# First block's bias and residual moved into the feed-forward's PSUM bank, a 128-row first layer, and attention scores released by halves

## The chip, the cores and the metric

The kernel runs on one core of one Trainium2 chip. That core has five engines with a queue of instructions each: TensorE (PE in the profile, its weight loads PEld), VectorE (DVE), ScalarE (ACT), GpSimd (POOL) and SyncE (SP), which here only issues DMAs. Each engine works through its queue in order; they meet at semaphores. The metric is the device time of one execution in microseconds. GpSimd and the DMA engines cannot reach PSUM, the memory that TensorE's products land in; VectorE and ScalarE can.

## The reference

The input is 16 sequences of 256 tokens with 128 channels, 4096 tokens in all, in float32. Four blocks follow one another, each on the layer-normed stream x and added to it:

```python
x = x + attn_a(layernorm(x), ...)      # block A, the one that the change touches most
x = x + ffn(layernorm(x), ...)         # 8 experts, each token goes to its best one
x = x + attn_b(layernorm(x), ...)      # causal attention, 16 heads of 8
x = x + ffn(layernorm(x), ...)

def attn_a(x):
    x1 = layer_norm(x + cumprod(cos(x in heads of 8)), gamma1, beta1)
    q  = cumprod(cos(x1[..., :16]))
    h  = relu(q @ w1.T + b1)           # 16 -> 512
    f  = h @ w2.T + b2                 # 512 -> 128
    return layer_norm(x1 + f, gamma2, beta2)

def attn_b(x):
    scores = relu(q @ k.T) * R_hat     # R_hat: a table by distance, one row per head
    return softmax(causal(scores) / sqrt(8)) @ v, then @ Wo + bo
```

## The kernel before, in words

The program is one launch with phases: a setup block, block A, routing, the first experts, the attention's projections, the attention, its output, routing again, the second experts. The first three and the attention matter here.

**Setup (lines 1463 to 1521).** ScalarE issues the eight loads of x; SyncE issues thirteen small loads, the transposed first weight `w1T` (16 rows by 512) first and `v` last; VectorE and GpSimd fill constants. The block ends for all engines together, when the last of them, SyncE, has issued its last small load.

**Block A (lines 77 to 392).** The 32 token tiles are worked in eight chunks of four tiles (NCH = 8, CT = 4), so a chunk is 128 partitions by 512 columns. Each engine has a list of stages with lags (`in_steps`), and in step s it runs each of them for chunk s minus the lag, in the order of the list. A step of this kind is called a chunk stage below. What links them:

- VectorE's `products_of_q` (L212) makes q of a chunk. TensorE's `turn_q` (L346) transposes it, ScalarE's `q_turned` (L308) copies it to `qT` (16 partitions by 512). Behind that copy in ScalarE's queue stand the cosines of the next chunk, which VectorE's `products_of_y` (L178, L184) and the statistics of the middle norm wait for; then GpSimd's `power("mid")` (L238), ScalarE's `normed("mid")` (L331), VectorE's `x1_of` (L193 to L205), ScalarE's `cosines_of_q`, and the next `products_of_q`. That is a loop through four engines with one turn per chunk stage.
- TensorE's `ffn` multiplies `w1T` by `qT` (L357: four products of 16 rows, 128 columns of weights and 512 moving columns) into two alternating banks, ScalarE's `hidden` (L316) applies bias and ReLU, and sixteen products (L366) sum the second layer into `ffn_bank[c % 2]`. In the profile each float32 product is two instructions, so L357 counts 8 and L366 32 per chunk. The last quarter of L366 waits for the fourth `hidden`, which stands behind `normed("mid")` on ScalarE. The routing logits of an older chunk (L382) run ahead of that quarter.
- GpSimd's `x1_and_b2` (L253) adds b2 to x1; VectorE's `norm_out` (L219) adds that to the feed-forward's bank and writes `t2`, takes the statistics (L150), GpSimd's `power("out")` makes the scale, and ScalarE's `normed("out")` (L331) normalizes from `t2`. GpSimd's `scale_out` (L257) multiplies by gamma2. In GpSimd's list `scale_out` stands ahead of `power("mid")`.

**Attention (lines 977 to 1236).** 96 units of 1024 score columns run in a loop of 12. Per sequence there are two units of tile 0 (eight heads by 128 keys) and four of tile 1 (four heads by 256 keys). Scores go to two alternating pairs of banks. TensorE's `scores` (L1073, or L1081 and L1086), ScalarE's ReLU for tile 1 (L1215), VectorE's `weigh` (L1158 and L1163, or four instructions of L1171), GpSimd's shift (L1204), TensorE's `turn` four units later (L1098), ScalarE's exp (L1224), TensorE's `average` (L1118). Before it writes the scores of unit g, TensorE waits until `weigh` of unit g - 2 is done with the bank pair:

```python
if not first(g, 2):
    pe.wait_ge(weighted_done, g - 1)
```

`turn` already has a wait of its own for each half of its eight transposes.

## Time and profile before

| | |
|---|---|
| median of 3 runs | 782.79 us (780.35 to 785.07) |
| the profiled execution | 781.54 us, of which the span of the core is 779.6 us |
| busy share of the span | PE 71%, PEld 59%, DVE 61%, ACT 49%, POOL 62% |
| mean granted TensorE clock | 0.842 of full speed |
| block A | about 16 to 177 us of the span |
| attention | about 365 to 596 us of the span |

The shares are means over phases with different limits, so each phase has to be read by itself. A row of the timeline gives start and length in us, engine, line, operation, out<-in with shapes, the number of instructions, and in brackets how long the engine stood idle before it and what ended that. The granted clock is a share of 2.4 GHz: 0.50 is the lower level, 1.2 GHz. The lengths of matmuls hold some of their pipeline, so the time that a run of n of them takes is read from start to start.

### The profile page before, as it was taken

To read this page: it belongs to the slowest core of one execution; us is meant where nothing else is said; L and a number is where in the kernel's file an instruction comes from. 1 tells how busy PE (TensorE), PEld (TensorE's weight loads), DVE (VectorE), ACT (ScalarE), POOL (GpSimd) and SP (SyncE) were. 2 spreads that over 40 slices of the span, in tenths; PEclk is the share of its full clock that TensorE was granted. 3 is DMA by queue.
4 is the path that set the end of the run, shared out by engine and by line. 5 is a ranking of instruction groups with operands and counts; after the bars stand their busy time and mean duration, and the time that the engine had idled before them with its cause. 6 is when DMAs were issued, how large, how long until landed. Compare 5 with 4: busy or idle time off the path is not lost. (4 is left out here: it accounts for less than half of the span.)

```text
span 779.6 us, 17067 instructions
## 1 busy us (share of the span) xinstructions
PE 550.6 (71%) x5170; PEld 461.2 (59%) x5171; DVE 474.3 (61%) x1724; ACT 381.4 (49%) x693; POOL 486.8 (62%) x497
## 2 busy tenths in 40 slices
PE   0089899940009999376899999999998830079993
PEld 0046555630009999254688888888886820079992
DVE  0468888428914444487688888787884960034451
ACT  1367777534032323066687888878785210022230
POOL 3548776323764556656787878878785617735663
PEclk9997766565559999699799999999999855579997
DMA  9992000000232332448423233232300002333320
GB/s 242 288 292 79 0 2 1 0 0 27 101 109 87 97 92 76 110 133 262 128 80 119 77 106 99 89 112 79 109 27 2 1 0 102 108 94 92 99 87 8
DMA packets 58276, 70.50 MB, mean 90 GB/s; under 512 B 6485, under 2 KB 50778, under 8 KB 55936
## 3 DMA queue, kind: packets, MB, share of 16 engines
q1 hardware_dynamic: 48448, 55.33, 24.7%
q0 software_dynamic: 5568, 12.63, 4.7%
q10 hardware_dynamic: 4224, 2.10, 1.0%
q8 instruction: 17, 0.28, 0.1%
q14 instruction: 19, 0.16, 0.1%
HBM read 38.50 MB, written 30.09 MB: 88 GB/s over the span
## 5 line engine op out<-in xcount | busy, mean ns | idle before, releaser
L1204 POOL TENSOR_TENSOR t_weighted<-t_weighted,t_top 128x1024 f32<-128x1024 f32 x96 | 180.5, 1894 | 40.4 <-DVE t_top L1163 25.6
L637 ACT ACTIVATE e_hidT<-e_hid_bank 128x512 f32<-128x512 f32 x78 | 46.6, 597 | 175.0 <-PE e_hid_bank L719 175.0
L1224 ACT ACTIVATE t_probs<-t_turned 128x512 f32<-128x512 f32 x192 | 104.2, 598 | 10.8 <-PE t_turned L1098 10.8
L1098 PE MATMUL t_turned<-ident,t_weighted 128*128 128x128 f32 x768 | 103.2, 278 | 2.6 <-ACT t_probs L1224 2.6
L711 PE MATMUL e_xT_bank<-ident,e_xt 128*128 128x128 f32 x78 | 22.8, 292 | 105.3 <-DMA e_xt<-slots 102.9
L541 POOL DMA_INDIRECT slots<-routed,slot x64 | 63.6, 994 | 51.5 <-DVE slot L496 32.6
L1171 DVE CUSTOM_DVE_ANT_0 t_weighted<-t_score,table 128x256 f32<-128x256 f32 x256 | 92.8, 421 | 4.5 <-PE t_turned L1098 4.4
L1098 PEld LDWEIGHTS t_turned<-ident,t_weighted 128*128 128x128 f32 x768 | 86.6, 143 | 6.2 <-issue 4.0
L719 PE MATMUL e_hid_bank<-e_xT,e_up_w 128*128 128x128 f32 x624 | 87.1, 284 | 0.1
L729 PE MATMUL e_y_bank<-w,e_hidT 128*128 x624 | 82.7, 276 | 0.2
L719 PEld LDWEIGHTS e_hid_bank<-e_xT,e_up_w 128*128 128x128 f32 x624 | 78.4, 197 | 2.3 <-issue 0.5
L1215 ACT ACTIVATE t_score<-t_score 128x1024 f32<-128x1024 f32 x64 | 64.5, 1008 | 25.0 <-PE t_score L1086 24.4
L729 PEld LDWEIGHTS e_y_bank<-w,e_hidT 128*128 128x128 f32 x624 | 76.0, 192 | 0.6 <-issue 0.6
L711 PEld LDWEIGHTS e_xT_bank<-ident,e_xt 128*128 128x128 f32 x78 | 11.5, 147 | 108.3 <-DMA e_xt<-slots 104.6
L676 DVE COPY e_up_w<-w 128x512 f32 x78 | 33.3, 427 | 49.2 <-PE e_hid_bank L719 30.2
L665 DVE COPY e_xT<-e_xT_bank 128x128 f32<-128x128 f32 x78 | 22.1, 284 | 58.0 <-PE e_xT_bank L711 58.0
L366 PEld LDWEIGHTS a_ffn_bank<-w2T,a_hT 128*128 128x128 f32 x256 | 46.0, 280 | 11.5 <-issue 8.4
L649 POOL DMA_INDIRECT out<-e_yt,e_number x39 | 39.5, 1014 | 21.0 <-issue 21.0
L649 POOL DMA_INDIRECT expert_out<-e_yt,e_number x39 | 39.8, 1020 | 20.3 <-issue 20.3
L1118 PE MATMUL t_ctxT_bank<-t_probs,values 128*9 128x128 f32 x1536 | 51.8, 276 | 0.2 <-ACT t_probs L1224 0.2
L357 PE MATMUL a_h_bank<-a_qT,w1T 16*128 16x512 f32 x64 | 49.7, 933 | 2.3 <-ACT a_qT L308 1.3
L366 PE MATMUL a_ffn_bank<-w2T,a_hT 128*128 128x128 f32 x256 | 48.7, 371 | 0.0
(197 smaller groups left out, 1122.0 us busy)
## 6 DMA issues: line engine op xcount, KB each, us to landing
slots<-blank SPq DMA_DIRECT2D x2, 5011.5 KB, 32.7
e_xt<-slots SPq DMA_DIRECT2D x78, 128.5 KB, 2.1
qs<-query_parts SPq DMA_DIRECT2D x48, 192.0 KB
ks<-key_parts SPq DMA_DIRECT2D x48, 192.0 KB
query_parts<-p_split_q SPq DMA_DIRECT2D x16, 192.0 KB, 2.8
key_parts<-p_split_k SPq DMA_DIRECT2D x16, 192.0 KB, 3.6
values<-v_ones SPq DMA_DIRECT2D x16, 144.0 KB, 2.1
x<-in_L_attn_a_x ACTq DMA_DIRECT2D x8, 256.0 KB, 7.9
```

The source lines that it names most:

```text
L357: nc.tensor.matmul(h_bank[f % 2][:, :], const["w1T"][:, f * P:(f + 1) * P], qT[:, :], start=True, stop=True).then_inc(h_psum, 1)
L366: last = nc.tensor.matmul(ffn_bank[c % 2][:, k * C:(k + 1) * C], hT[:, f, k * P:(k + 1) * P], const["w2T"][:, f, :], start=(f == 0 and k = ...
L541: nc.gpsimd.indirect_dma_start(out=slots_dram[:, :], out_offset=bass.IndirectOffsetOnAxis(ap=const["slot"][:, t:t + 1], axis=0), in_=route ...
L649: nc.gpsimd.indirect_dma_start(out=y_dram[:, :], out_offset=bass.IndirectOffsetOnAxis(ap=number[:, u:u + 1], axis=0), in_=yt[:, u, :], in_ ...
L719: last = nc.tensor.matmul(hid_bank[u % 2][:, k * P:(k + 1) * P], up_w[u % 2][:, k * P:(k + 1) * P], xT[:, u % 2, :], start=True, stop=True)
L729: last = nc.tensor.matmul(y_bank[u % 2][:, 0:C], hidT[:, u % 2, k * P:(k + 1) * P], w["w2"][:, bass.ds(e * (NHC * C) + k * C, C)], start=( ...
L1098: last = nc.tensor.transpose(turned_bank[half][:, j * P:(j + 1) * P], weighted[u % W][:, (half * 4 + j) * P:(half * 4 + j + 1) * P], const ...
L1118: last = nc.tensor.matmul(ctxT_bank[k * GAP:k * GAP + HD + 1, h // PER * P:(h // PER + 1) * P], values[b][:, (j * NH + h) * (HD + 1):(j * ...
L1171: last = nc.vector.tensor_tensor_reduce(out=weighted[u % W][:, own], in0=score_banks[u % 2][:, own], in1=table[:, head + k, SEQ - keys:SEQ ...
L1204: nc.gpsimd.tensor_tensor(view, view, tops[u % W][:, 0:heads].unsqueeze(2).broadcast_to((P, heads, (tile + 1) * P)), ALU.subtract).then_in ...
L1215: nc.scalar.activation(score_banks[u % 2][:, :], score_banks[u % 2][:, :], ACT.Relu).then_inc(relu_done, 1)
L1224: nc.scalar.activation(probs[u % 4][:, half * 512:(half + 1) * 512], turned_bank[half][:, :], ACT.Exp).then_inc(exped, 1)
```

## The change

In block A, `x1_and_b2` goes from GpSimd to TensorE. It writes b2 to the chunk's bank with a product of a new constant `row_0` (ones in row 0, zero elsewhere) and the b2 row, repeated for four tiles, and adds the four tiles of x1 with identity products; the feed-forward's products then add to that. It is issued ahead of `turn_q`. VectorE's addition in `norm_out` is gone; statistics and the norm read the bank itself. `w1T` and `qT` get 128 rows, of which 112 are zero: they are cleared by a memset on VectorE, which SyncE's small loads wait for, and by one on GpSimd. In the attention, `weigh` of tile 1 signals twice, after each half of its heads, and `scores` waits for each half by itself.

```diff
-        qT = sb("qT", [NQ, CT * P])
+        qT = sb("qT", [P, CT * P])
@@ block A, VectorE
             def norm_out(c):
-                step = Steps(dve, steps["z2"], c, 3)
+                step = Steps(dve, steps["z2"], c, 2)
                 dve.wait_ge(ffn_psum, c + 1)
-                dve.wait_ge(x1b_ready, c + 1)
-                step(nc.vector.tensor_tensor(part(t2, c), ffn_bank[c % 2][:, :], part(t1, c), ALU.add))
-                stats_of("out", t2, c, step)
+                stats_of("out", ffn_bank[c % 2], c, step)
@@ block A, GpSimd
-            def x1_and_b2(c):
-                pool.wait_ge(x1_ready, c + 1)
-                nc.gpsimd.tensor_tensor(tiles(t1, c), tiles(y, c), each_tile("b2"), ALU.add).then_inc(x1b_ready, 1)
+            nc.gpsimd.memset(qT[:, :], 0.0)
             in_steps(((power("out"), 3), (x_and_beta2, 0), (scale_out, 3), (power("mid"), 1), (power("in"), 0),
-                      (power("moe"), 3), (angles_of_y, 0), (x1_and_b2, 1)))
+                      (power("moe"), 3), (angles_of_y, 0)))
@@ block A, ScalarE
-                nc.scalar.copy(qT[:, :], qT_bank[0:NQ, :]).then_inc(qT_sbuf, 1)
+                if c == 0:
+                    act.wait_ge(blank_runs, 1)
+                nc.scalar.copy(qT[0:NQ, :], qT_bank[0:NQ, :]).then_inc(qT_sbuf, 1)
...
-                        to, of = part(dst, c, k), part(src, c, k)
+                        to = part(dst, c, k)
+                        of = part(src, c, k) if n != "out" else ffn_bank[c % 2][:, k * C:(k + 1) * C]
@@ block A, TensorE
+            def x1_and_b2(c):
+                if c >= 2:
+                    pe.wait_ge(normed_out, c - 1)
+                nc.tensor.matmul(ffn_bank[c % 2][:, :], const["row_0"][:, :],
+                                 const["b2"][:, :].unsqueeze(1).broadcast_to((P, CT, C)),
+                                 start=True, stop=False, skip_group_check=True)
+                pe.wait_ge(x1_ready, c + 1)
+                for k in range(CT):
+                    nc.tensor.matmul(ffn_bank[c % 2][:, k * C:(k + 1) * C], const["ident"][:, :], part(y, c, k),
+                                     start=False, stop=False, skip_group_check=True)
+
             def turn_q(c):
+                if c == 0:
+                    pe.wait_ge(loads, SMALL_LOADS)
+                x1_and_b2(c)
                 pe.wait_ge(q_ready, c + 1)
...
-                if c >= 2:
-                    pe.wait_ge(steps["z2"], 3 * (c - 2) + 1)
...
-                                                const["w2T"][:, f, :], start=(f == 0 and k == 0), stop=(f == NFC - 1),
+                                                const["w2T"][:, f, :], start=False, stop=(f == NFC - 1),
@@ attention, TensorE
-                if not first(g, 2):
-                    pe.wait_ge(weighted_done, g - 1)
-                elif u == 1:
+                if first(g, 2) and u == 1:
                     pe.wait_ge(places["v_sbuf"], NCH)
                 if tile == 0:
                     for k in range(heads):
+                        if k % (heads // 2) == 0 and not first(g, 2):
+                            pe.wait_ge(weighted_done, g * 2 + (2 * k // heads - 3))
...
                 for half in range(2):
...
+                    if not first(g, 2):
+                        pe.wait_ge(weighted_done, g * 2 + (half - 3))
@@ attention, VectorE, tile 1
-                last.then_inc(weighted_done, 1)
+                    if k % (heads // 2) == heads // 2 - 1:
+                        last.then_inc(weighted_done, 1)
@@ setup
-            w1T=sb("w1T", [NQ, FFN]), ...
+            w1T=sb("w1T", [P, FFN]), ...
+            sp.wait_ge(w1_blank, 1)
-            small = [(const["w1T"][:, :], ins["L0_attn_a_w1"]),
+            small = [(const["w1T"][0:NQ, :], ins["L0_attn_a_w1"]),
+            nc.vector.memset(const["w1T"][:, :], 0.0).then_inc(w1_blank, 1)
             nc.vector.memset(blank[:, 0:2 * C], 0.0)
+            nc.gpsimd.memset(const["row_0"][:, :], 0.0)
...
+            nc.gpsimd.memset(const["row_0"][0:1, :], 1.0)
```

For tile 0, `weigh` now adds two to `weighted_done` at once, and the other waits on it count in twos.

## Rows read from the trace of the kernel before

**Rows 1.** Page, part 2: granted TensorE clock in tenths, 40 slices of 19.5 us.

```profile
PEclk9997766565559999699799999999999855579997
```

**Rows 2.** Windows, three chunk stages: us, busy by engine (instructions), clock, DMA share, GB/s.

```profile
67.16:81.64 14.48, 11.51 (x56) 8.07 (x56) 12.17 (x52) 11.78 (x29) 11.97 (x15) 0.88 0.00 1
...
81.64:97.45 15.81, 14.49 (x56) 9.03 (x57) 13.18 (x52) 12.00 (x29) 11.42 (x15) 0.68 0.00 1
...
97.45:113.60 16.15, 14.58 (x57) 9.55 (x57) 13.83 (x52) 12.72 (x31) 13.24 (x16) 0.68 0.00 1
```

**Rows 3.** Windows of 1 us, stage from 113.60, columns as above.

```profile
118.00:119.00 1.00, 1.00 (x3) 0.55 (x2) 1.00 (x4) 0.07 (x1) 0.94 (x1) 0.50 0.00 0
...
125.00:126.00 1.00, 1.00 (x6) 1.00 (x6) 0.54 (x1) 1.00 (x4) 0.93 (x1) 0.50 0.00 0
...
128.00:129.00 1.00, 1.00 (x10) 1.00 (x10) 0.26 (x1) 0.97 (x5) 0.92 (x2) 1.00 0.00 0
```

**Rows 4.** Timeline, stage from 67.16: start, length, engine, line, operation [idle before].

```profile
68.82 1.98 PE L357 MATMUL a_h_bank<-a_qT,w1T 16*128 16x512 f32 x4
...
74.87 1.02 POOL L238 TENSOR_TENSOR a_rstd_mid<-a_vare_mid,minus_half 128x4 f32<-128x4 f32 x1 [0.18 <-DVE a_vare_mid L159]
...
81.64 0.61 PE L346 MATMUL a_qT_bank<-ident,a_ang 128*16 128x128 f32 x4 [2.01 <-DVE a_ang L212]
```

**Rows 5.** Timeline, stage from 113.60, TensorE and POOL.

```profile
113.60 0.73 PE L346 MATMUL a_qT_bank<-ident,a_ang 128*16 128x128 f32 x4 [1.09 <-DVE a_ang L212]
...
115.11 7.19 PE L357 MATMUL a_h_bank<-a_qT,w1T 16*128 16x512 f32 x8
...
121.22 1.26 POOL L257 TENSOR_TENSOR y<-y,gamma 128x512 f32<-128x512 f32 x1 [2.29 <-ACT y L331]
...
122.23 5.49 PE L366 MATMUL a_ffn_bank<-w2T,a_hT 128*128 128x128 f32 x24
...
122.45 1.02 POOL L238 TENSOR_TENSOR a_rstd_mid<-a_vare_mid,minus_half 128x4 f32<-128x4 f32 x1
...
128.37 1.14 PE L366 MATMUL a_ffn_bank<-w2T,a_hT 128*128 128x128 f32 x8
```

**Rows 6.** Timeline: L202 in an earlier stage, then the end of block A.

```profile
110.25 0.20 DVE L202 TENSOR_SCALAR a_turns<-a_ang 128x64 f32<-128x64 f32 x1
...
141.83 1.27 POOL L253 TENSOR_TENSOR t<-y,b 128x512 f32<-128x512 f32 x1 [1.39 <-DVE y L194]
...
142.01 1.14 DVE L202 TENSOR_SCALAR a_turns<-a_ang 128x64 f32<-128x64 f32 x1
...
147.17 7.19 PE L357 MATMUL a_h_bank<-a_qT,w1T 16*128 16x512 f32 x8
...
154.29 4.85 PE L366 MATMUL a_ffn_bank<-w2T,a_hT 128*128 128x128 f32 x24
...
160.96 0.69 DVE L219 TENSOR_TENSOR t<-a_ffn_bank,t 128x512 f32<-128x512 f32 x1 [4.10 <-PE a_ffn_bank L366]
```

**Rows 7.** Timeline, setup and first chunk.

```profile
0.81 0.41 SPq L1485 DMA_DIRECT2D w1T<-in_L_attn_a_w  x1
...
0.93 0.27 DVE L1490 MEMSET blank<- 128x256 f32 x1 [0.79 <-PEq L1530]
...
15.70 1.26 POOL L249 TENSOR_TENSOR xb<-x,beta 128x512 f32<-128x512 f32 x1 [3.52 <-DMA v<-in_L_attn_b_v]
```

**Rows 8.** Waits of TensorE in attention: who for whom, total us, times, longest us.

```profile
PE t_score L1081 <- DVE t_top L1171: 8.4, 16, 1.6
```

**Rows 9.** Timeline of attention.

```profile
402.26 0.91 PEld L1098 LDWEIGHTS t_turned<-ident,t_weighted 128*128 128x128 f32 x8
...
402.91 0.42 DVE L1171 CUSTOM_DVE_ANT_0 t_weighted<-t_score,table 128x256 f32<-128x256 f32 x1
...
403.74 0.28 PE L1081 MATMUL t_score<-after,ident 128*128 128x256 bf16 x1 [0.33 <-DVE t_top L1171]
...
404.08 0.27 PE L1081 MATMUL t_score<-after,ident 128*128 128x256 bf16 x1
```

More of the change, by code:

```diff
@@ L106, in block_a @@
         cos_q = sem("cos_q")
-        x1b_ready = sem("x1b_ready")
         xb_ready = sem("xb_ready")
@@ L148, in stats_of @@
                 for k in range(CT):
-                    of = part(src, c, k) if src is not routed else routed[:, c * CT + k, C:2 * C]
+                    if src is routed:
+                        of = routed[:, c * CT + k, C:2 * C]
+                    elif n == "out":
+                        of = src[:, k * C:(k + 1) * C]
+                    else:
+                        of = part(src, c, k)
                     last = nc.vector.bn_stats(stats[n][:, k, :], of)
@@ L351, in ffn @@
                 pe.wait_ge(qT_sbuf, c + 1)
-                if c == 0:
-                    pe.wait_ge(loads, SMALL_LOADS)
                 for f in range(NFC):
@@ L1160, in weigh @@
                         in0=score_banks[u % 2][:, :].rearrange("p (h k) -> p h k", h=heads), scalar=RELU_FLOOR,
-                        in1=near_table[:, head:head + heads, :], op0=ALU.max, op1=ALU.mult).then_inc(weighted_done, 1)
-                    dve.wait_ge(weighted_done, g + 1)
+                        in1=near_table[:, head:head + heads, :], op0=ALU.max, op1=ALU.mult).then_inc(weighted_done, 2)
+                    dve.wait_ge(weighted_done, g * 2 + 2)
                     nc.vector.tensor_reduce(tops[u % W][:, 0:heads], weighted[u % W][:, :].rearrange(
@@ L1202, in shift @@
                 else:
-                    pool.wait_ge(weighted_done, g + 1)
+                    pool.wait_ge(weighted_done, g * 2 + 2)
                 nc.gpsimd.tensor_tensor(view, view, tops[u % W][:, 0:heads].unsqueeze(2).broadcast_to(
@@ L1374, in program @@
         const = dict(
-            ident=sb("ident", [P, P]), before=sb("before", [P, P], BF16), ones=sb("ones", [P, P], BF16),
+            ident=sb("ident", [P, P]), row_0=sb("row_0", [P, P]),
+            before=sb("before", [P, P], BF16), ones=sb("ones", [P, P], BF16),
             zero=sb("zero", [P, NE * NT]), order=sb("order", [P, NE]), tileno=sb("tileno", [P, SLOT_TILES]),
@@ L1381, in program @@
             wq=sb("wq", [P, C]), wk=sb("wk", [P, C]), wv=sb("wv", [P, C]), wo=sb("wo", [P, C]),
-            w1T=sb("w1T", [NQ, FFN]), w2T=sb("w2T", [P, NFC, C]), b1=sb("b1", [P, NFC]))
+            w1T=sb("w1T", [P, FFN]), w2T=sb("w2T", [P, NFC, C]), b1=sb("b1", [P, NFC]))
         rows = {"b2": "L0_attn_a_b2", "gamma1": "L0_attn_a_gamma1", "beta1": "L0_attn_a_beta1",
@@ L1465, in setup @@
         pool_made = stack.enter_context(nc.semaphore("pool_made"))
+        w1_blank = stack.enter_context(nc.semaphore("w1_blank"))
         block = stack.enter_context(nc.Block())
```

## The prediction, made before the changed kernel was run

> **What bounds the kernel now.** I read the page's clock line first. Through block A it stands at 7, 6, 5, then 5, 6, while experts and most of the attention run at 9 [rows 1]. So I cut block A by its chunk stages, from one `turn_q` to the next. They all do the same work, yet one takes 14.48 us at a mean clock of 0.88 and the next two 15.81 and 16.15 us at 0.68 [rows 2]. TensorE is busy for 11.5 to 14.6 us of each: nearly full, but not the limit by itself.
>
> Inside the stage from 113.60 the order is plain: the 16-row products of L357 fill 115.1 to 122.3, the 128-row ones of L366 follow [rows 5]. TensorE is busy without a gap through both. While it ran L357 the clock stood at 0.50, the lower level of 1.2 GHz; it still stood there at 125, after L366 had begun, and was 1.00, 2.4 GHz, at 128, with L366 and logits behind it and no idle time [rows 3, 5]. At the high level four instructions of L357 take 1.98 us, 0.50 each; at the low one eight take 7.19, 0.90 each. L366 takes 1.14 for eight at the high level, 0.14 each, and 5.49 for 24 at the low one, 0.23 each [rows 4, 5].
>
> What does this slowness delay? Not the loop directly: its links are VectorE, ScalarE, GpSimd and one transpose. But `hidden` waits for L357, `normed("out")` stands behind `hidden` on ScalarE, `scale_out` waits for that and stands ahead of `power("mid")` on GpSimd, and `power("mid")` is in the loop. In the fast stage `scale_out` starts 6.3 us after the stage and `power("mid")` 7.7 us [rows 2, 4]; in the slow one 7.6 and 8.85 us [rows 5]. That is how a cold TensorE costs 1.1 us of loop.
>
> In the attention TensorE works through its queue nearly without idle time; the one wait that returns is that of the scores for VectorE's last L1171: 16 times, 8.4 us in all, one of them 1.6 us [rows 8].
>
> **The change part by part.** The sum is made against the profiled execution, 781.5 us, a span of 779.6 and 1.9 around it. It lies 1.25 us under the median of the runs, 782.8, and that is added at the end.
>
> *Setup, +0.6.* SyncE's first small load left at 0.81. Now it waits for a memset of 512 columns, queued first on VectorE; 256 columns took 0.27 from 0.93 on [rows 7], so it is over near 1.45 and SyncE starts up to 0.7 us late. SyncE is the last to leave the setup, and GpSimd waits for its last load, `v`, until 15.70 [rows 7], so the delay reaches everything. The bounds are 0 (if the queue's later loads catch up) and 0.7. GpSimd's new memsets stand in that 3.5 us wait and in the setup that it leaves early: nothing. If that cover went they would cost under 1 us.
>
> *The stages of block A, -3.3.* What goes: GpSimd's L253, 1.27, and VectorE's L219, 0.69 [rows 6]. Both have idle time after them, and neither is in the loop, so their removal by itself gives nothing, with one exception. At 142 L253 ran beside VectorE's L202, which took 1.14 us instead of the 0.2 that it takes elsewhere [rows 6]: 0.9 back. The Trainium skill (SBUF, State Buffer, section Who interferes with whom) says that VectorE's two-port modes and GpSimd lock each other out of a shared port pair; the row agrees. What the 128 rows give: I take it that L357 then holds the clock as L366 does, since full-height products are what ran before each rise. Then the stages from 81.64 and 113.60 get the fast stage's order. Their gains are 15.81 - 14.48 = 1.3 and 8.85 - 7.7 = 1.1. The stage from 97.45 loses its time elsewhere; I promise nothing from it. Bounds: -5 (four slow stages at 14.5) and 0.
>
> What is added: `x1_and_b2`, in TensorE's queue between the last L366 of the older chunk and `turn_q`, which is in the loop. b2 is a product of 512 columns, two instructions, and x1 four of 128, eight instructions. By the rows of like shape this is 2 x 0.50 + 8 x 0.14 = 2.1 us at the high level and 2 x 0.90 + 8 x 0.23 = 3.6 at the low one. Its waits are early: `normed_out` of two chunks before, and x1, ready some 3 us before q. TensorE stood idle for 2.01 us ahead of `turn_q` in the fast stage [rows 4], 1.09 in the slow one [rows 5]. So at the high level it fits into the idle time to 0.1 us, and I cost it at nothing; at the low level it would put 1.6 to 2.5 us into the loop per stage. `turn_q`, `turn_xn` and all of `ffn` stand behind it. Statistics and norm from PSUM: no row shows these shapes, but L219, with one operand in PSUM, takes 0.69 [rows 6] and the all-SBUF L193 of the same shape equally 0.69, so I take 0, within 0.1 per instruction either way; both have slack until `hidden`.
>
> *The end of block A, -4.5.* After the last `turn_q` nothing overlaps, and TensorE is the chain. L357 runs from 147.17, L366's 24 from 154.29 to 159.1, logits and the last eight to 160.96, then L219, 0.69, and the statistics at 161.65 [rows 6]. At the high level: eight L357 at 0.5 and about 0.5 of waiting for ScalarE give 151.7; 24 L366 at 0.14 give 155.1; logits and the last quarter as before 1.8, 156.9; no L219. That is 4.7 less. If L366 stays cold, 24 at 0.23, it is 2.7 less. I take 4.5.
>
> *Attention, -4.8.* The wait before the scores was 0.33 us [rows 9], and TensorE's own second half of the scores starts 0.34 after the first [rows 9]. VectorE's third L1171 begins 0.69 after the first, so the first half is free 0.69 before the whole. TensorE can therefore start at once, and the second half arrives as VectorE finishes. A gain of 0.3 to 0.34 in 15 of 16 places is 4.8. Bounds: all 8.4, and 0 if the time is lost to the next wait. The second wait per unit could cost something: `turn` has such a wait in the middle of its eight weight loads, and they run through in 0.91 us, 0.11 each, without a gap [rows 9]. I take nothing, at most 0.1 for each of 96 units.
>
> Sum: 0.6 - 3.3 - 4.5 - 4.8 = -12.0, so 769.5 against the profiled execution and 771 against the median.
>
> **The rivals.** *The clock stays as it is.* The 112 added rows are zeros and may not count. The Trainium skill (TensorE: Matmul & The Clock Gate, Part 1) has the gate follow how busy the engine has been and says nothing of rows; by that the height changes nothing. Against it stands a TensorE without idle time that stays at 0.50 through L357 and rises behind L366 [rows 3, 5]. Then 2.4 of the 3.3 and all of the end but L219's 0.7 are gone, and `x1_and_b2`, at the high level since it follows L366, overruns the 1.09 of idle time by 1.0 in five stages, +5: 0.6 - 0.9 - 0.7 + 5 - 4.8 = -0.8, 782. Chance 0.12.
>
> *x1_and_b2 holds up turn_q* (the slower side). It runs at the low level, 3.6 us against 1.09 of idle time, +2.5 in five stages. This decides wherever the older chunk's last L366 ends less than 3.6 us before q is ready. For it: in the fast stage TensorE also idles ahead of that last quarter, and a longer idle time could take the clock down just there. Against it: `x1_and_b2` itself fills the idle time, and at 128 the clock was up. 0.6 - 0.9 - 0.7 + 12.5 - 4.8 = +6.7, 789.5. Chance 0.09.
>
> *The attention gives nothing.* TensorE's early half lands in a later wait, for GpSimd or ScalarE. Against it: those have idle time of their own and TensorE shows no other repeated wait [rows 8]. 771 + 4.8 = 776. Chance 0.17.
>
> **How the numbers follow.** The forecast has 0.60, its own range 765 to 776; 0.02 is left for what I haven't seen. What counts as a difference is 0.5%, 3.9 us. Faster is the forecast, the third rival and a little of the first: 0.78. Same is most of the first, 0.13. Slower is the second, 0.09. The range 763 to 780 adds the attention's larger bound below and reaches toward the first rival above; about 0.18 is left out, nearly all of it above.
>
> **What would show it.** Right: a clock of 0.9 or more over chunk stages of about 14.5 us, L357 at 0.5 per instruction, `scale_out` over before `power("mid")` in each, the last statistics some 5 us nearer to the last `turn_q`; in the attention the wait of L1081 for L1171 under 0.2 us and groups of six units 0.3 shorter. Wrong: L357 at 0.9 (first rival); no idle time ahead of `turn_q` and q waiting for it (second); an unchanged attention with a new releaser ahead of L1098 or L1118 (third). Setup later by more than 0.7 us would be a term that I missed.

## The result: 773.7 us, and the profile after

The changed kernel takes 773.68 us (median of 10 runs, 769.9 to 778.6) against 781.3 before (10 runs, 780.0 to 785.1): a ratio of 0.9911, 95% interval 0.9882 to 0.994. The profiled execution took 773.5, its span 771.6 (before 779.6), its mean clock 0.869 (before 0.842).

The clock line of the page, as in [rows 1]:

```profile
PEclk9998999965559999699799999999999755589997
```

Block A now stands at 8 and 9 instead of 5 to 7. But it is hardly shorter. From the first `turn_q` to the last there are seven stages; they took 107.5 us before and take 109.5 now. The windows of three of them (stretch and its length in us; busy time of PE, PEld, DVE, ACT and POOL, with the number of instructions; granted clock; DMA share and GB/s):

```profile
70.82:86.22 15.40, 11.44 (x67) 8.11 (x66) 10.92 (x41) 11.57 (x28) 9.62 (x13) 1.00 0.00 1
86.22:102.48 16.26, 14.32 (x67) 9.82 (x68) 13.12 (x59) 12.10 (x29) 10.33 (x13) 0.79 0.00 1
102.48:116.54 14.06, 11.38 (x68) 8.05 (x65) 9.81 (x43) 10.75 (x26) 9.16 (x13) 1.00 0.00 0
```

The first has a clock of 1.00 and still takes 15.4 us, where the stage of 14.48 before had 0.88 [rows 2]: length and clock don't go together.

Where the time went in the two profiled spans:

| part | before | after | difference | predicted |
|---|---|---|---|---|
| start to first `turn_q` | 37.46 | 37.49 | 0.0 | +0.6 |
| first to last `turn_q` | 107.45 | 109.52 | +2.1 | -3.3 |
| last `turn_q` to the first routing product | 35.46 | 29.74 | -5.7 | -4.5 |
| to the first score (routing, experts, projections) | 184.24 | 183.33 | -0.9 | 0 |
| first score to first output product | 232.0 | 227.2 | -4.8 | -4.8 |
| to the second routing product | 38.65 | 40.25 | +1.6 | 0 |

These are single executions. The halves alone, an experiment below whose setup and block A are those of before, differ from before by +1.5, +1.3 and -0.9 us in the first three rows; so +2.1 says that the stages gained nothing, and hardly how much they lost.

Two things eat the stages' gain. First, the sum stands in front of `turn_q`. TensorE in the stage from 86.22 (start, length, engine, line, operation, idle before); L378 is the second layer, L348 the product of b2, L353 the four identity products, L362 `turn_q`:

```profile
98.06 1.97 PE L378 MATMUL a_ffn_bank<-w2T,a_hT 128*128 128x128 f32 x8 [1.71 <-ACT a_hT L317]
99.83 1.91 PE L348 MATMUL a_ffn_bank<-b,row 128*128 128x512 f32 x2
101.53 1.10 PE L353 MATMUL a_ffn_bank<-y,ident 128*128 128x128 f32 x8
102.48 0.60 PE L362 MATMUL a_qT_bank<-ident,a_ang 128*16 128x128 f32 x4
```

and VectorE's q of that chunk:

```profile
100.76 0.42 DVE L216 TENSOR_TENSOR_SCAN a_ang<-a_runs_q,a_begins_q 128x64 f32<-128x64 f32 x1 [0.89 <-ACT a_begins_q L277]
```

q was ready at 101.18 and was turned at 102.48, 1.3 us late. The last quarter and b2 ran at the low level, after 1.71 us of idle time. In three stages the turn is 1.3, 1.3 and 2.2 us late, in the other four 0.05.

Second, VectorE's scan L182, in the loop, takes 2.0 to 2.3 us in three of the seven stages, where it took 1.22 to 1.23 in every stage before. In one of them GpSimd's add of beta2, L251, began 0.04 us ahead of it (the first line of either fence); in the next stage it did not run beside it (the second line):

```profile
89.00 2.31 DVE L182 TENSOR_TENSOR_SCAN t<-a_runs_y,a_begins_y 128x512 f32<-128x512 f32 x1 [1.36 <-ACT a_begins_y L277]
...
105.26 1.23 DVE L182 TENSOR_TENSOR_SCAN t<-a_runs_y,a_begins_y 128x512 f32<-128x512 f32 x1 [2.60 <-ACT a_begins_y L277]
```

```profile
88.96 1.27 POOL L251 TENSOR_TENSOR xb<-x,beta 128x512 f32<-128x512 f32 x1
...
103.98 1.27 POOL L251 TENSOR_TENSOR xb<-x,beta 128x512 f32<-128x512 f32 x1
```

In the next stage the late turn delays the scan by itself, the add is over at 105.25, and the scan has its 1.23. So the two losses take turns. Before, `norm_out`'s add stood ahead of the variance that GpSimd's `power("out")` waits for. GpSimd waited for it even with `x1_and_b2` to run first, 1.18 us in the stage of [rows 5]; that wait put off the add of beta2 to the end of the scan (117.68 and 117.73):

```profile
115.80 1.02 POOL L238 TENSOR_TENSOR a_rstd_out<-a_vare_out,minus_half 128x4 f32<-128x4 f32 x1 [1.18 <-DVE a_vare_out L159]
...
116.51 1.22 DVE L178 TENSOR_TENSOR_SCAN t<-a_runs_y,a_begins_y 128x512 f32<-128x512 f32 x1 [0.78 <-ACT a_begins_y L278]
...
117.68 1.26 POOL L249 TENSOR_TENSOR xb<-x,beta 128x512 f32<-128x512 f32 x1
```

(In the kernel before; L178 and L249 are its scan and its add of beta2.)

After the last `turn_q` TensorE runs at the high level (L371 is the first layer), against 7.19, 4.85 and L219 at 160.96 in [rows 6]:

```profile
148.71 3.86 PE L371 MATMUL a_h_bank<-a_qT,w1T 128*128 128x512 f32 x8
152.41 2.84 PE L378 MATMUL a_ffn_bank<-w2T,a_hT 128*128 128x128 f32 x24
```

In the attention the 16 waits of [rows 8], 8.4 us, have become a single one of 0.5 us at the start. The halves now start one by one (L1094; 0.34 us apart in [rows 9]), 0.53 apart where the second is held up:

```profile
PE t_score L1094 <- DVE t_top L1184: 0.5, 1, 0.5
```

```profile
411.72 0.27 PE L1094 MATMUL t_score<-after,ident 128*128 128x256 bf16 x1
...
412.25 0.28 PE L1094 MATMUL t_score<-after,ident 128*128 128x256 bf16 x1
```

### The profile page after: what moved, and what is told of

The parts are those of the page before. It is cut to its first block and busy times, and to the rows that moved or that the text cites. A ratio compares the mean times of both kernels' runs of the same rounds, so it can differ in the third digit from the quotient of the medians.

```text
span 771.6 us, 17356 instructions
## 1 busy us (share of the span) xinstructions
PE 543.5 (70%) x5250; PEld 458.1 (59%) x5251; DVE 468.4 (61%) x1717; ACT 378.5 (49%) x693; POOL 475.6 (62%) x492
## 5 line engine op out<-in xcount | busy, mean ns | idle before, releaser
L1111 PE MATMUL t_turned<-ident,t_weighted 128*128 128x128 f32 x768 | 104.9, 280 | 3.2 <-ACT t_probs L1238 3.2
L1229 ACT ACTIVATE t_score<-t_score 128x1024 f32<-128x1024 f32 x64 | 65.1, 1017 | 21.6 <-PE t_score L1099 20.1
L1099 PE MATMUL t_score<-ks,qs 72*128 72x256 bf16 x256 | 48.1, 279 | 0.0
L695 DVE TENSOR_TENSOR e_yt<-e_y_bank,e_xt 128x128 f32<-128x128 f32 x78 | 22.8, 292 | 35.9 <-PE e_y_bank L741 35.6
L378 PE MATMUL a_ffn_bank<-w2T,a_hT 128*128 128x128 f32 x256 | 34.0, 289 | 14.3 <-ACT a_hT L317 14.3
```

What stands on the lines that cost most here:

```text
L1099: last = nc.tensor.matmul(own[:, k, :], qs[b][:, h, tile * P:(tile + 1) * P], ks[b][:, h, 0:keys], start=False, stop=True, skip_group_chec ...
L1111: last = nc.tensor.transpose(turned_bank[half][:, j * P:(j + 1) * P], weighted[u % W][:, (half * 4 + j) * P:(half * 4 + j + 1) * P], const ...
L1229: nc.scalar.activation(score_banks[u % 2][:, :], score_banks[u % 2][:, :], ACT.Relu).then_inc(relu_done, 1)
```

## The experiments

All are timed against the kernel before, in three groups of four (the changed kernel apart from them), each on a chip of its own (medians of before 779.96, 779.08, 781.47). Ratios are therefore what is compared.

| kernel | us | ratio to before, 95% interval |
|---|---|---|
| changed | 773.68 | 0.9911 [0.9882, 0.9940] |
| halves alone | 776.25 | 0.9965 [0.9942, 0.9988] |
| 128 rows alone | 781.97 | 1.0031 [1.0008, 1.0054] |
| sum alone | 777.07 | 0.9937 [0.9914, 0.9961] |
| sum and halves, 16 rows | 773.95 | 0.9930 [0.9902, 0.9958] |
| changed, sum inside the first layer | 774.44 | 0.9934 [0.9902, 0.9966] |
| changed, beta2 late | 767.61 | 0.9862 [0.9827, 0.9897] |
| the same with 16 rows | 771.4 | 0.9864 [0.9838, 0.9889] |
| changed, sum inside and beta2 late | 772.38 | 0.9917 [0.9887, 0.9946] |
| the same, first beta2 late too | 771.77 | 0.9893 [0.9854, 0.9931] |
| the same with 16 rows | 782.6 | 1.0038 [1.0005, 1.0071] |
| changed, every beta2 late | 767.04 | 0.9814 [0.9789, 0.9838] |
| the same, b2 in the gap | 764.75 | 0.9778 [0.9752, 0.9804] |

To compare stages I cut the loop at its links. It runs from `turn_q` over ScalarE's copy and cosines to VectorE's scan, add and statistics of y, GpSimd's `power("mid")`, ScalarE's norm, VectorE's x1 and angles, ScalarE's cosines and VectorE's scan of q, and back. Each link is the end of its instruction less the end of the one before; sums in us over the seven stages of one profiled execution. The last two columns are the granted clock of the first layer, by its first two products and its last two, as means over the second to the seventh stage. (In the first stage of every kernel the clock reads 1.00 while the first two products take 3.5 to 3.8 us, as they do at the low level; it is left out.)

```
kernel                    to cos y  scan  add, stat.  power  norm  x1 to q  late turn  sum    clock of first layer
before                        20.8   8.8        23.5   12.6  11.8     29.5        0.5  107.5   0.77  0.60
halves alone                  20.6   8.8        23.8   11.3  11.8     32.1        0.4  108.8   0.82  0.52
128 rows alone                21.8   8.8        23.8   14.6  11.8     29.5        0.4  110.7   0.59  0.95
sum alone                     19.9  12.6        21.3   10.0  11.8     31.1        2.7  109.5   0.92  0.63
sum and halves, 16 rows       19.9  12.7        20.9   10.0  11.8     31.2        4.1  110.7   0.95  0.65
after                         20.0  11.8        22.4   10.0  11.8     28.6        5.0  109.5   0.93  0.97
sum inside first layer        21.5  12.8        22.3   11.8  12.0     27.3        0.4  108.1   0.59  1.00
beta2 late                    20.7   8.8        22.0   10.0  11.8     26.0        4.0  103.2   1.00  1.00
beta2 late, 16 rows           19.9   8.8        22.0   10.0  11.8     31.2        4.4  108.0   0.99  0.70
sum inside, beta2 late        21.3   8.8        21.3   14.2  12.5     28.6        0.4  107.1   0.65  1.00
the same, first too           21.8   8.8        22.0   14.8  12.6     28.6        0.4  109.0   0.64  1.00
the same, 16 rows             20.6   8.8        21.8   13.9  18.3     26.1        7.1  116.6   0.79  0.83
every beta2 late              19.9   8.8        22.0   10.0  11.8     29.9        2.9  105.1   1.00  1.00
the same, b2 in the gap       21.2   8.8        22.0   11.4  11.8     28.6        0.4  104.1   0.92  0.95
```

The first two rows have the same block A: by them a sum differs by 1.3 us from execution to execution, `power("mid")` by 1.3 and the link from x1 to q by 2.6.

The two clock columns follow different parts of the change. The last two products run at a mean of 0.95 to 1.00 in every kernel with 128 rows and at 0.52 to 0.70 in those with 16 (0.83 where the sum stands between the halves). The first two run at 0.92 to 1.00 wherever the sum stands ahead of `turn_q`, with 16 rows as with 128, and at 0.59 to 0.82 elsewhere. `power("mid")` goes with the first two: `normed("out")`, which `scale_out` waits for, stands on ScalarE behind the `hidden` of the second product. (With the sum inside the first layer and beta2 where it was, it costs only 11.8, since the slow scan makes the variance late as well.) Behind the `hidden` of the third product stands `normed("mid")`, but that begins later anyway: in the stage of [rows 5] this `hidden` is over at 121.72 and the norm begins at 123.77. Only the kernel with 16 rows and the sum between the halves pays there (norm 18.3).

**Halves alone.**

```diff
-                if not first(g, 2):
-                    pe.wait_ge(weighted_done, g - 1)
+                    if not first(g, 2):
+                        pe.wait_ge(weighted_done, g * 2 + (half - 3))
```

> The kernel before with the score halves alone (waits by half in attention), nothing else. Theory: attention from the first score product to the first product of its output shrinks by 4.8 us, as it does in the changed kernel, the output stage after it gives 1.6 back, so the kernel takes 777 to 778 us against 781.3, and block A stays as it was (144.9 us to the last turn of q, 180.4 to the first routing product). Rival, that all of the gain of the changed kernel is the halves': 774. Rival, that the halves only pay once block A ends earlier: 781.

0.9965, about 2.7 us. From the first score to the first output product 228.2 us (before 232.0), then 40.1 (before 38.65): the theory, its time a little short of the 777 to 778 against 781.3 that it named.

**128 rows alone.**

```diff
-        qT = sb("qT", [NQ, CT * P])
+        qT = sb("qT", [P, CT * P])
-            w1T=sb("w1T", [NQ, FFN]), ...
+            w1T=sb("w1T", [P, FFN]), ...
```

> The kernel before with the 128-row first layer alone (zeroed rows below the 16, their two memsets and the wait of the first load); b2 and the residual stay on GpSimd and VectorE. Theory: the zero rows raise the granted clock by themselves, and nothing new stands ahead of the turn of q, so the stages shrink by the 3.3 us that was predicted and the end of block A by some 4: 773 to 775 us. Rival, that the rows give nothing without the 4 + 1 products that the sum adds: 781 to 782, clock 0.50 in the first layer as before. Rival, that the last quarter stays slow because TensorE idles ahead of it: the stages gain under 1 us, the end 3 to 4, 777.

Slower by 0.3%, so my theory fell, and both rivals with it in part: the end of block A did gain (35.46 to 31.20 us), and the stages lost 1.9 to 3.2 (110.7 against 108.8 and 107.5). In the loop, `power("mid")` costs 14.6 instead of 11.3 and 12.6. A stage with 128 rows, TensorE (L349 `turn_q`, L360 the first layer) and GpSimd (L257 `scale_out`, L238 the powers):

```profile
68.89 1.02 PE L349 MATMUL a_qT_bank<-ident,a_ang 128*16 128x128 f32 x4 [2.01 <-DVE a_ang L212]
69.97 1.12 PE L379 MATMUL a_xnT_bank<-ident,routed 128*128 128x128 f32 x4
70.88 5.62 PE L360 MATMUL a_h_bank<-a_qT,w1T 128*128 128x512 f32 x8
```

```profile
76.84 1.27 POOL L257 TENSOR_TENSOR y<-y,gamma 128x512 f32<-128x512 f32 x1 [2.30 <-ACT y L334]
78.06 1.02 POOL L238 TENSOR_TENSOR a_rstd_mid<-a_vare_mid,minus_half 128x4 f32<-128x4 f32 x1
```

TensorE was idle for 2.01 us, the turn then ran at 1.02 (0.60 at the high level), and the first layer began low, 128 rows or not: 5.62 us for eight, where four take 1.98 at the high level. Its first four take 3.62 at a clock of 0.50, its last four 2.21 at 0.85. So the rows raised the clock of the second half, and TensorE, done earlier, stood idle ahead of the turn for 1.1 to 3.3 us (before 0 to 2.0); from that longer wait, I take it, comes the low start of the first half.

**The changed kernel with 16 rows.**

```diff
-    nc.tensor.matmul(h_bank[f % 2][:, :], const["w1T"][:, f * P:(f + 1) * P], qT[:, :],
+    nc.tensor.matmul(h_bank[f % 2][:, :], const["w1T"][0:NQ, f * P:(f + 1) * P], qT[0:NQ, :],
```

> The changed kernel with the first layer's products cut to 16 rows again; sum on TensorE and halves stay. Theory: the granted clock in the first layer falls back to 0.50 in every stage that was slow before, the sum ahead of the turn of q then runs slow in more of them, and the end of block A loses some 4 us: 779 to 783 us. Rival, that the rows do nothing and the products of the sum hold the clock: 774, as the changed kernel. Rival, that the clock is lower and only the end of block A feels it: 777.

0.9930 against 0.9911 of the changed kernel: no difference that can be told, as the first rival said. `power("mid")` stays at 10.0. Windows of 1 us inside the first layer, with 128 rows (the changed kernel), then with 16:

```profile
89.00:90.00 1.00, 1.00 (x3) 0.25 (x1) 1.00 (x1) 1.00 (x2) 1.00 (x2) 0.50 0.00 0
```

```profile
74.00:75.00 1.00, 1.00 (x3) 0.48 (x2) 1.00 (x6) 1.00 (x4) 0.00 (x0) 0.50 0.00 0
87.00:88.00 1.00, 1.00 (x4) 0.37 (x2) 0.00 (x0) 0.97 (x4) 0.92 (x3) 1.00 0.00 0
```

TensorE is busy through all three. 128 rows are seen at 0.50 (1.2 GHz) too, and 16 rows at 0.50 and at 1.00 (2.4 GHz). Height alone doesn't set the level, but it is not without effect. In the stage from 132.67 of the changed kernel and that from 132.82 of this one, the first two products run alike and are followed by the same wait; the last two (the second line of each) then take 1.98 with 128 rows and 3.78 with 16:

```profile
133.94 1.98 PE L371 MATMUL a_h_bank<-a_qT,w1T 128*128 128x512 f32 x4 [0.23 <-ACT a_qT L309]
136.53 1.98 PE L371 MATMUL a_h_bank<-a_qT,w1T 128*128 128x512 f32 x4 [0.61 <-ACT a_hT L317]
```

```profile
134.08 1.98 PE L371 MATMUL a_h_bank<-a_qT,w1T 16*128 16x512 f32 x4 [0.23 <-ACT a_qT L309]
136.67 3.78 PE L371 MATMUL a_h_bank<-a_qT,w1T 16*128 16x512 f32 x4 [0.61 <-ACT a_hT L317]
```

Over whole executions the mean clock is 0.863 to 0.873 in the ten executions of the changed kernel and 0.851 to 0.860 in these nine. So the rows do raise the clock; the time doesn't follow, because the loop doesn't wait for the second half of the layer.

**The sum inside the first layer.**

```diff
 def turn_q(c):
-    x1_and_b2(c)
     pe.wait_ge(q_ready, c + 1)
 ...
     for f in range(NFC):
+        if f == 2:
+            x1_and_b2(c)
```

> The changed kernel with the five products of the sum moved from ahead of the turn of q to between the first and the last two products of the first layer, where TensorE waits for ScalarE. Theory: the turn of q follows its own input by 0.1 us again in every stage instead of 1.3 to 2.2 in three of them, the eight stages shrink by 4 to 5 us in all, 769 us. Rival, that VectorE's scan colliding with GpSimd's add of beta2 is what makes the stages long: the three late turns are replaced by three more slow scans (2.3 against 1.2 us) and the kernel gains 1 us or less, 773. Rival, that the sum delays the second layer there: 774 to 776.

The turns are on time (0.4 us in all, from 5.0), yet 0.9934: no gain. The scan is slow in five stages (12.8 us), as the rival had it; and `power("mid")` rises to 11.8, all of it in the last stage (3.6 us).

**Beta2 late.**

```diff
-in_steps(((power("out"), 3), (x_and_beta2, 0), (scale_out, 3), ...
-          (power("moe"), 3), (angles_of_y, 0)))
+in_steps(((power("out"), 3), (first_x_and_beta2, 0), (scale_out, 3), ...
+          (power("moe"), 3), (angles_of_y, 0), (later_x_and_beta2, 0)))
```

> The changed kernel with GpSimd's add of beta2 moved behind the angles of y in its list for every chunk but the first. New theory: the stage loop runs over VectorE, GpSimd and ScalarE, and its length is 13.8 us plus what GpSimd's and VectorE's instructions take from each other when they overlap. Then the scan of y takes 1.23 us in every stage again (it took 2.0 to 2.3 in three), 2.9 us less; the late turns of q behind the sum stay or spread (0 to 4 us more): 770 to 774 us. Rival, that the scan's length has another cause than the add of beta2: still 2.0 to 2.3 in three stages, 774. Rival, that the add only takes its time from the next instruction of VectorE: the scan short, the stages as long as before.

0.9862, better than expected. Every scan takes 1.22 to 1.23 us, and the stages 103.2 instead of 109.5. Of the 6.3 us, 3.0 are the scan; 2.6 lie in the link from x1 to q, which GpSimd's angles of y disturb in fewer stages in this execution, and which differs as much between two executions of the same block A. The add, now behind the angles, is over at 83.54, 0.7 us before the scan of y begins:

```profile
84.22 1.22 DVE L182 TENSOR_TENSOR_SCAN t<-a_runs_y,a_begins_y 128x512 f32<-128x512 f32 x1 [0.58 <-ACT a_begins_y L285]
```

```profile
82.27 1.27 POOL L251 TENSOR_TENSOR xb<-x,beta 128x512 f32<-128x512 f32 x1
```

That the overlap with this add lengthened the scan is thus shown: one add was moved, and no scan is slow in any of the seven kernels that have it moved.

**Both.**

> The changed kernel with both: the sum's products between the first and the last two of the first layer, and the add of beta2 behind the angles of y (all chunks but the first). New theory: the two losses hid each other, since a late turn of q moved the scan clear of the add; with both gone the loop has no late turn (0.06 us after q) and no slow scan (1.23), seven stages of 14.0 to 15.0 us, some 102 against 108 us: 767 to 770 us. Rival, that taking both away brings the next overlap (VectorE's minus_mean beside GpSimd's product with gamma2) into all stages: 105 to 107 us, 772. Rival, that the stages are set by TensorE after all: 109, 774.

0.9917, the first rival's time, though not by the overlap that it named. Scans are short, turns on time, and `power("mid")` takes 14.2. GpSimd, with L263 `scale_out` now ahead of L240 `power("mid")`, in the stage from 97.83, where VectorE had the variance ready at 104.79:

```profile
104.65 1.28 POOL L263 TENSOR_TENSOR y<-y,gamma 128x512 f32<-128x512 f32 x1 [4.02 <-ACT y L341]
105.88 1.01 POOL L240 TENSOR_TENSOR a_rstd_mid<-a_vare_mid,minus_half 128x4 f32<-128x4 f32 x1
```

```profile
97.83 0.60 PE L369 MATMUL a_qT_bank<-ident,a_ang 128*16 128x128 f32 x4 [3.28 <-DVE a_ang L216]
...
99.10 3.34 PE L380 MATMUL a_h_bank<-a_qT,w1T 128*128 128x512 f32 x4
102.28 1.02 PE L356 MATMUL a_ffn_bank<-b,row 128*128 128x512 f32 x2
```

This is the old loss of [rows 5]: TensorE is idle for 3.28 us ahead of `turn_q`, the first layer (L380) begins low, `hidden` and `normed("out")` are late. It isn't the sum's own work that holds `hidden` up: the two products that `normed("out")` stands behind are ahead of the sum (L356, from 102.28 on), and they took 3.34 us instead of 1.98.

**Both, and the first beta2.** (x_and_beta2 as a whole behind the angles.)

> As the run before it, with the first chunk's add of beta2 moved too, so that the first power of the variance on GpSimd no longer stands behind the wait for the last small load. Theory: that power starts at 13.9 us instead of 16.9, the whole program follows 3.1 us earlier: 764 to 767 us. Rival, that the loads of x or the first chunk's x1 (which needs the same small loads) catch it: under 0.5 us, as the run before it.

The first power starts at 13.1 us and the first turn at 33.7 (36.9 in the run before), but the stages take 2 us more; 0.9893 and 0.9917 have overlapping intervals.

**The same with 16 rows.**

> The run before it with the first layer's products cut to 16 rows. New theory: TensorE isn't in the stage loop but for one transpose, so the stages stay within 2 us in all, and only the end of block A, where TensorE is the chain, loses 1 to 3 us by its lower clock: 1 to 4 us slower than with 128 rows. Rival (the reason that the prediction gave), that the lower clock also delays the power of the mid variance behind the product with gamma2: 1.1 to 1.3 us more in each of at least four stages, 6 us or more slower. Rival, that the rows do nothing: equal.

1.5% slower, 0.9893 to 1.0038: the rival's time, but not in its link (`power("mid")` 13.9, with 128 rows 14.8). Here, with the sum between the halves, the rows count: the norm costs 18.3 instead of 12.6, the late turns 7.1 instead of 0.4, the end of block A 38.8 us instead of 31.4 (the profiled execution, 787.4, is one of the slowest of its twelve). Three stages take 18.5 to 20.1 us, at clocks of 0.63 and 0.58 in the second and third, and ScalarE's norm for x1 (L333) stands behind a `hidden` (L317) that waits 3.63 us for TensorE, which runs the sum from 89.52 to 93.23 and the last two products after it, both at the low level:

```profile
95.34 0.69 ACT L317 ACTIVATE a_hT<-a_h_bank,b 128x512 f32<-128x512 f32 x1 [3.63 <-PE a_h_bank L372]
95.93 1.63 ACT L333 ACTIVATE t<-t,a_offset_mid,a_rstd_mid 128x128 f32<-128x128 f32 x4
```

**Every beta2 late, the sum ahead of the turn.**

> The changed kernel with GpSimd's add of beta2 behind the angles of y for every chunk, the first too; the sum stays ahead of the turn of q. Theory: to the gain of the run with the later chunks alone (767.6) come the 3.1 us by which the first power of the variance gets free of the wait for the small loads: 764 to 765 us, first turn of q near 34 us, scans of 1.23. Rival, that a gain at the head is lost again in the stages, as it was with the sum moved into the first layer (stages 2 us longer, no gain in the time): 767 to 768.

0.9814; the first turn is at 33.8 us (37.8 with the later chunks' adds alone), of which the stages give 1.9 back (105.1 against 103.2, no more than two executions can differ by). Its interval touches that of 0.9862, so the head's worth, near 0.5%, isn't certain.

**B2 in the gap.**

```diff
 def ffn(c): ...
         if f == NFC - 1 and c >= 2:
             logits(c - 2)
+        if f == NFC - 1 and c + 1 < NCH:
+            b2_of(c + 1)
         pe.wait_ge(h_sbuf, c * NFC + f + 1)
```

> The run before it with the product of b2 for the next chunk's bank moved into TensorE's wait ahead of the last quarter; only the four identity products stay ahead of the turn of q. Theory: the turn of q follows its input by 0.06 us in every stage (it was 1.2 to 1.3 late in three), since 1.0 us of products at the high level and 1.9 at the low one are gone from there and fill idle time: 3 to 4 us less, 761 to 762. Rival, that the product stands in the way of the last quarter, which it delays by its own 1 to 2 us: equal or up to 3 us slower. Rival, that with less work ahead of the turn of q the clock falls, and the power of the mid variance waits for the product with gamma2 as in the runs with the sum in the first layer: 767 to 770.

0.9778, the best version: 764.75 us. TensorE in the stage from 95.50, with L384 the last quarter, L357 the identity products and L366 `turn_q`:

```profile
104.67 1.10 PE L348 MATMUL a_ffn_bank<-b,row 128*128 128x512 f32 x2
106.40 1.16 PE L384 MATMUL a_ffn_bank<-w2T,a_hT 128*128 128x128 f32 x8 [0.63 <-ACT a_hT L317]
107.40 1.06 PE L357 MATMUL a_ffn_bank<-y,ident 128*128 128x128 f32 x8
109.57 0.61 PE L366 MATMUL a_qT_bank<-ident,a_ang 128*16 128x128 f32 x4 [1.11 <-DVE a_ang L216]
```

b2 fills what was idle time, the last quarter keeps the high level, and `turn_q` waits for q again instead of q for `turn_q`. In one stage, behind 2.39 us of idle time, the first layer begins low and `power("mid")` is late after all (2.8 us): this takes 1.4 of the 2.5 us back, and is what the second rival had in mind. The intervals of this run and the one before it overlap (to 0.9804, from 0.9789); the late turns, 2.9 to 0.4 us, are plain.

**Beta2 late with 16 rows.**

> The changed kernel with the later chunks' adds of beta2 moved (767.6 us), but with the first layer's products at 16 rows. Theory: the sum's products ahead of the turn of q carry the clock, as in the changed kernel, which took the same time with 16 rows; so the power of the mid variance still follows its input by 1.37 us in all stages, and the rows are worth 0 to 3 us, at the end of block A: 768 to 771. Rival, that the rows are needed once the stages are short, as in the runs with the sum in the first layer, where 16 rows cost 11 us: 774 to 779.

0.9864 against 0.9862, made on different chips: no difference in the ratio, to some 0.4% either way. The theory: `power("mid")` stays at 10.0, though the last two products of the first layer run at 0.70 instead of 1.00. (The stages of 108.0 and 103.2 us are those of the slowest of six executions and the fastest.)

**The sum alone.**

> The kernel before with the sum on TensorE alone: b2 and the residual by products into the bank, statistics and norm from the bank; 16 rows, scores by wholes. Theory: from the two runs with and without it (0.9930 with the halves, 0.9965 for the halves alone) it is worth 0.35%, 2 to 3.5 us: 777 us; in block A the power of the mid variance follows its input by 1.37 us in all stages but the last, and the scan collides in some. Rival, that it needs the 128 rows and costs time without them, as the prediction had it: 781 to 787.

0.9937, some 4.9 us where the theory had 2 to 3.5, without any row added. `power("mid")` is at 10.0, the scan at 12.6. The 14 us after the last turn have a clock of 0.88 where before had 0.52, and the end of block A takes 30.0 us (35.46 before).

## Why the prediction came out near, and where it was wrong

The time, 773.7, lay in the range and in the forecast's own. Profile against profile, though, 8.0 us were gained where 12.0 had been forecast, and the term of the stages had the wrong sign, +2.1 for -3.3. That the time still came out near is in part luck: the end of block A, the setup and the projections were 1.2, 0.6 and 0.9 us better than I had them.

*"What the 128 rows give: I take it that L357 then holds the clock as L366 does"* is the step that failed, not in what the rows do to the clock but in what the clock is worth there. The signs that I named for being right came: a mean clock of 0.92 over the stages, the first layer at 0.50 per instruction nearly everywhere, `scale_out` over before `power("mid")` in each stage. But the stages took 14.1 to 17.8 us, the rows alone cost 0.3%, and in the changed kernel no time is lost without them. What the stages gained, `power("mid")` from 12.6 (11.3 with the halves alone) to 10.0, at most the predicted 1.3 + 1.1 and a little, came by the path that I described; but that path hangs on the first two products of the layer, and it is the sum that brings these up. Its ten instructions stand in what was TensorE's idle time ahead of `turn_q`; where they stand inside the first layer instead, with the add of beta2 late, the loss is back (14.2 and 14.8). The rows bring up the last two products, for which the loop doesn't wait. At the end of block A either does: 35.46 us became 31.2 with the rows alone and 30.0 with the sum alone (34.6 with neither, in the run of the halves).

I had read [rows 3] as full height against low height. The row before L357 in [rows 5] tells as much: 1.09 us of idle time ahead of L346. In the trace of before, the first two products ran at 1.00 behind 0 and 0.38 us of idle time ahead of the turn, at 0.72 behind 0.84 and at 0.50 behind 1.09, 1.67 and 2.01 (at 0.90, though, behind 1.51). The Trainium skill (TensorE: Matmul & The Clock Gate, Part 1) has the clock follow how busy the engine has been, which I weighed as a rival; the first two products agree with it, with 16 rows as with 128. The last two, at 3.78 us with 16 rows and 1.98 with 128 behind like work and a like wait, show that height counts as well, which that page doesn't say.

*"At the high level it fits into the idle time to 0.1 us, and I cost it at nothing"* was off by 4.5 us over seven stages: it is the place of the second rival, hit in three stages instead of five. The 2.01 us that I fitted it into was the longest idle time ahead of any `turn_q` in the loop; the others were 1.51, 0.38, 0.84, 1.09, none and 1.67, and the 1.09 that I took for the slow stage stands at its start, while at its end `turn_q` followed the last quarter without a wait. And in that stage x1 is ready 2.3 us before q (126.87 and 129.16), not some 3. In the three late stages the low level follows TensorE's wait ahead of the last quarter (4.5, 1.7 and 2.1 us); in others a wait of 1.6 to 2.0 is followed by the high one.

*"Both have idle time after them, and neither is in the loop, so their removal by itself gives nothing"* missed what GpSimd runs into when its input comes earlier: +3.0 us of scan, which moving one add takes away. The Trainium skill (SBUF — State Buffer, Who interferes with whom) lets a VectorE instruction with two inputs in SBUF and a reading GpSimd instruction block one another, whichever is first. The trace agrees: the scan began 0.04 us after the add, and took 1.08 more than its 1.23.

The attention was predicted at -4.8 and is -4.8 in its own stretch. The output stage behind it took 1.6 us longer, so the halves are worth 2.7 us by their own run. The setup cost nothing that shows: the first small load left at 1.50 instead of 0.81, but `v` landed as before and L251 began at 15.72 [rows 7].

By parts: the sum 0.63%, the halves 0.35%, together 0.98%; the whole change measured 0.89%, and sum with halves 0.70%. That leaves the rows, where the sum stands ahead of the turn, nothing that these intervals can tell from zero.

Left open: why the clock falls behind one wait and not behind another as long, how the rows come to count for it, why the projections before the first score take 0.9 us less and the attention's output 1.6 more, and how the earlier angles of y, disturbing q in some stages and not in others (26.0 to 31.1 us), could be kept apart.

## What to carry to other kernels

When work is taken away, an engine off the loop gets its input earlier and starts its next work earlier: look up which instruction of the loop that work will then run beside, and move it to where it ends before the next one starts. Work added to TensorE can pay by where it stands, in the idle time ahead of a product that others wait for; the same work elsewhere loses it. When a change has several parts, run each alone before crediting one: here the part that was meant to raise the clock did so where the loop didn't wait, and one costed at nothing raised it where the loop did. A mean clock over a stage doesn't tell the two apart; the clock of the instruction that is waited for does.

## What the hardware showed

In the first layer, two products of 16 rows ran at the high level (1.98 us) right behind the sum and `turn_q`, and the next two at the low one (3.78), where 128 rows stayed at the high one (1.98). So what stood ahead showed in the first half's clock, and the rows in the second's. With TensorE idle ahead of the turn, 128 rows too began at 0.50. The rows alone, with the last two products at 0.95 and the first two at 0.59, made the kernel 0.3% slower. A scan of 1.23 us with both inputs in SBUF took up to 2.31 beside a GpSimd add that had started 0.04 us before it.
